# Weight loads ahead of SyncE's row waits, an out projection after unit 20, and keys spread first by diagonal blocks

**Profile.** One profiled execution on the slowest core, in us unless ns is written; L12 is line 12 of the kernel. 1 busy time (PEld: TensorE's weight loads), 2 busy tenths in 40 slices (PEclk: granted clock), 3 DMA queues, 4 the chain that ended last, 5 costly groups with the idle time before them and its releaser, 6 DMA issues.

```text
span 403.9 us, 6911 instructions; the slowest of 8 cores (397.3 to 403.9 us)
## 1 busy us (share of the span) xinstructions
PE 319.8 (79%) x2754; PEld 248.5 (62%) x2754; DVE 167.3 (41%) x360; ACT 118.7 (29%) x320; POOL 92.1 (23%) x148
## 2 busy tenths in 40 slices
PE   7999687778799888994964584387695898899996
PEld 6887467668696455653532341243582787588896
DVE  0757999799964111000000000000468645816101
ACT  1748586775403111001000000000242002334330
POOL 1911458587701000000000000000554101100000
PEclk9987996889999999998886988876987999999999
DMA  7938996999999699999999999999997000000000
GB/s 182 271 152 254 303 347 200 242 284 332 344 343 329 212 319 332 332 341 343 342 343 343 338 347 331 330 341 342 262 324 262 2 0 2 0 2 2 0 2 15
DMA packets 18059, 94.84 MB, mean 235 GB/s; under 512 B 4164, under 2 KB 5707, under 8 KB 9964
## 3 DMA queue, kind: packets, MB, share of 16 engines
q1 hardware_dynamic: 18028, 94.41, 72.1%
HBM read 94.20 MB, written 0.20 MB: 234 GB/s over the span
## 4 chain that ended last, share of the span: by engine, by line
PE 42%; DMA 18%; DVE 13%; issue 7%; ACT 3%; SPq 3%; POOL 1%; DVEq 0%; ACTq 0%; POOLq 0%
PE ps L1646 39%; DMA arena<-in_e_w 18%; DVE arena L1360 2%; SPq L621 2%; POOL arena L816 1%; ACT ps L1037 1%; PE ps L1927 1%; DVE arena L1352 1%; SPq L614 1%; PE ps L1655 1%; DVE arena L596 1%; DVE stats L1219 1%; ACT arena L1088 1%; ACT arena L923 1%; DVE arena L1516 0%
## 5 line engine op out<-in xcount | busy, mean ns | idle before, releaser
L1646 PE MATMUL ps<-arena 128*32 128x192 f32 (+15 forms) x1936 | 194.7, 410 | 59.5 <-issue 35.6
L1646 PEld LDWEIGHTS ps<-arena 128*32 128x32 f32 (+12 forms) x1936 | 135.3, 137 | 103.6 <-issue 89.8
L1480 DVE TENSOR_TENSOR arena<-ps,arena 128x48 f32<-128x48 f32 x32 | 6.7, 208 | 136.1 <-PE ps L1927 135.3
L1646 PE MATMUL ps<-arena,ident 128*128 128x196 f32 (+2 forms) x220 | 52.8, 395 | 13.0 <-POOL arena L816 8.6
L1646 PE MATMUL ps<-ident 128*128 128x128 f32 x438 | 57.1, 284 | 1.6 <-POOL ident L751 1.6
L1646 PEld LDWEIGHTS ps<-ident 128*128 128x128 f32 x438 | 53.5, 197 | 5.0 <-issue 3.1
L1646 PEld LDWEIGHTS ps<-arena,ident 128*128 128x128 f32 (+2 forms) x220 | 43.0, 218 | 19.9 <-POOL arena L816 11.0
L816 POOL TENSOR_TENSOR arena<-arena 128x784 f32<-128x784 f32 (+1 forms) x24 | 43.2, 1804 | 39.4 <-DMA arena<-bc_rows 17.0
L1088 ACT ACTIVATE arena<-arena 128x48 f32<-128x48 f32 x32 | 7.2, 243 | 136.1 <-DVE arena L1480 136.0
L1360 DVE TENSOR_TENSOR_SCAN arena<-ps,arena 128x784 f32<-128x784 f32 x23 | 40.9, 1782 | 4.4 <-ACT ps L1037 4.3
L1037 ACT ACTIVATE ps<-arena 128x192 f32<-128x192 f32 x92 | 33.2, 411 | 7.9 <-DVE arena L1360 7.9
(11 more groups left out here) (214 smaller groups left out, 197.0 us busy)
## 6 DMA issues: line engine op xcount, KB each, us to landing
arena<-in_e_w SPq DMA_DIRECT2D x63, 1152.0 KB, 26.5
arena<-bc_rows SPq DMA_DIRECT2D x8, 784.0 KB, 8.0
arena<-in_mlp_w SPq DMA_DIRECT2D x10, 576.0 KB, 9.9
arena<-in_e_w SPq DMA_DIRECT2D x2, 576.0 KB, 35.3
arena<-in_patches SPq DMA_DIRECT2D x2, 294.0 KB, 5.9
arena<-in_tok_w SPq DMA_DIRECT2D x2, 288.0 KB, 4.3
arena<-in_fwd_w_in SPq DMA_DIRECT2D x1, 576.0 KB
arena<-in_bwd_w_in SPq DMA_DIRECT2D x1, 576.0 KB
```

Source lines behind the costliest of these rows:

```text
L1646: return pe.matmul(dst, lhsT, rhs, start=start, stop=stop)
```

**Timings so far.**

| what | value |
|---|---|
| time, median of 3 runs | 403.3 us (402.56 to 405.59) |
| the profiled execution | 405.61 us, span of its slowest core 403.9 us |
| spans of the eight cores | 397.3 to 403.9 us |
| busy PE, DVE, ACT, POOL | 319.8, 167.3, 118.7, 92.1 us |
| chain that ended last | PE 42%, DMA 18%, DVE 13%, issue 7%, ACT 3%, SyncE's queue 3%, POOL 1% |
| weights of the experts | 63 loads of 1152 KB and two of 576 KB, on SyncE's queue |

**Computes.**

```python
# Mamba, for the forward and the backward direction
proj = einsum('bld,ed->ble', xconv, W_x); Bt, Ct = the two last parts of proj
def step(h, inp):
    u, d, b, c = inp
    h = exp(d[..., None] * A) * h + (d * u)[..., None] * b[:, None, :]
    return h, einsum('bdn,bn->bd', h, c)
y = (ys + xconv * D) * silu(z);  out = einsum('bld,ed->ble', y, W_out)
# 64 experts, each 192 -> 768 -> 192, one slot per expert and image
# attention
q, k, v = x @ in_w.T + in_b;  p = softmax(q @ k.T / sqrt(16));  out = (p @ v) @ out_w.T
```

**Patch.** There are three parts. SyncE gives out the whole of pairs 3 and 4, ahead of the waits for the second direction's rows, and puts the two loads of pair 5 between those waits. The second out projection of the backward direction comes after the sum of unit 20 instead of unit 19. In attention the keys are projected and copied ahead of the queries; the block-diagonal tile is zeroed by GpSimd beforehand, and only the diagonal blocks, 32 rows by 98 columns for each of the four images, are written, four operations on VectorE and two on GpSimd in place of four on each; all scores then wait for all six. The softmax maxima and subtractions take two banks at a time.

```diff
@@ -75,11 +75,12 @@
 POOL_WAITS = (1, 2)
 IN_SBUF = 7
 AT_Z_PE, AT_Z, AT_ZS = ((1, 6, 8), (10, 11, 13)), ((3, 8, 9), (11, 12, 15)), ((3, 8, 9), (14, 15, 17))
-AT_OUT_PE, AT_OUT_NEXT = 14, (17, 19)
+AT_OUT_PE, AT_OUT_NEXT = 14, (17, 20)
 
 
 WARM_START, WARM_TOKENS, WARM_TURNED, WARM_MOE, WARM_DISPATCH, WARM_EXPERTS, WARM_GROUP = 8, 14, 2, 32, 6, 3, 5
 WARM_WKV, WARM_SUMS, WARM_WO, WARM_MIX, WARM_ATTENTION, WARM_GATE = 11, 20, 8, 11, 17, 15
+DVE_KEYS, POOL_KEYS = ((0, 0), (0, 1), (0, 2), (1, 0)), ((1, 1), (1, 2))
 WARM_HEADS, WARM_MLP, WARM_TURN = 1, 2, 3
 
 
@@ -591,11 +592,14 @@
         def way(v, r):
             return v if r == 0 else v[:, ::-1]
 
-        def spread_keys(eng, n, c):
-
-            return eng.tensor_tensor(kblk[:, 2 * n + c, :].rearrange("p (h l) -> p h l", l=TOKENS),
-                                     kT[:, c, n * TOKENS:(n + 1) * TOKENS].unsqueeze(1).broadcast_to([CH, 6, TOKENS]),
-                                     kmask.unsqueeze(2).broadcast_to([CH, 6, TOKENS]), ALU.mult)
+        def spread_keys(eng, c, g):
+
+            some = slice(32 * g, 32 * g + 32)
+            dst = kblk[some].rearrange("p (n c) x -> p n c x", c=2)[:, :, c, 98 * g:98 * g + 98]\
+                .rearrange("p n (h l) -> p n h l", h=2)
+            src = steps_of(kT[some, c, :]).unsqueeze(2).broadcast_to([32, 2 * NT, 2, TOKENS])
+            mask = kmask[some, 2 * g:2 * g + 2].unsqueeze(1).unsqueeze(3).broadcast_to([32, 2 * NT, 2, TOKENS])
+            return eng.tensor_tensor(dst, src, mask, ALU.mult)
 
         def unit(at):
             s, u = divmod(at, UNITS)
@@ -671,15 +675,14 @@
             pair_load(1)
             pair_load(2)
             store_rows(1)
-            w1_load(3)
+            pair_load(3)
             fetch_rows(1, 0, 0)
-            w2_load(3)
+            pair_load(4)
             fetch_rows(1, 1, 0)
             fetch_rows(1, 0, 1)
-            w1_load(4)
+            w1_load(EARLY_SLOTS)
             fetch_rows(1, 1, 1)
-            w2_load(4)
-            pair_load(EARLY_SLOTS)
+            w2_load(EARLY_SLOTS)
             sp.wait_ge(scanned, IN_SBUF + 1)
             w1_load(EARLY_SLOTS + 1)
             s_z.wait_filled(sp, 2 * DC - 1)
@@ -903,9 +906,12 @@
             pool.wait_ge(residual_added, 1)
             pool.memset(ctxT[CH:CH + 1, 1, :], 1.0).then_inc(const_ready, 1)
 
-            s_qk.wait_taken(pool, 1)
-            for n in range(0, 2 * NT):
-                spread_keys(pool, n, 1).then_inc(pool_keys_spread, 1)
+            own.step(pool.memset(flat(kblk), 0.0))
+            own.wait()
+            pool.nop().then_inc(const_ready, 1)
+            s_qk.wait_taken(pool, 0)
+            for c, g in POOL_KEYS:
+                spread_keys(pool, c, g).then_inc(pool_keys_spread, 1)
             s_m2.wait_taken(pool, 0)
             pool.tensor_tensor(flat(h), flat(h), flat(x5), ALU.add).then_inc(residual_added, 1)
 
@@ -1147,8 +1153,8 @@
             act.activation(x5two[0:CH, 0, :].rearrange("p (i o l) -> p i o l", o=2, l=TOKENS),
                            steps_of(place(s_x5T, 0, CH)).unsqueeze(2).broadcast_to([CH, IMAGES, 2, TOKENS]),
                            ACT.Identity, bias=aff5[:, 1, 0:1], scale=aff5[:, 0, 0:1]).then_inc(x5two_ready[0], 1)
-            copy_out(s_qk, 0, flat(qT), place(s_qk, 0, CH, 2 * T))
-            copy_out(s_qk, 1, flat(kT), place(s_qk, 1, CH, 2 * T))
+            copy_out(s_qk, 0, flat(kT), place(s_qk, 0, CH, 2 * T))
+            copy_out(s_qk, 1, flat(qT), place(s_qk, 1, CH, 2 * T))
             once(x5, 2, once_normed)
             for i in range(NT):
                 s_sc.wait_taken(act, 2 * i + 1)
@@ -1558,18 +1564,18 @@
             TS(x5two[0:CH, 1, :].rearrange("p (i o l) -> p i o l", o=2, l=TOKENS),
                steps_of(place(s_x5T, 1, CH)).unsqueeze(2).broadcast_to([CH, IMAGES, 2, TOKENS]),
                aff5[:, 0, 1:2], aff5[:, 1, 1:2], ALU.mult, ALU.add).then_inc(x5two_ready[1], 1)
-            s_qk.wait_taken(dve, 1)
-            for n in range(2 * NT):
-                spread_keys(dve, n, 0).then_inc(dve_keys_spread, 1)
+            s_qk.wait_taken(dve, 0)
+            dve.wait_ge(const_ready, 6)
+            for c, g in DVE_KEYS:
+                spread_keys(dve, c, g).then_inc(dve_keys_spread, 1)
             vm = vmask.rearrange("p h d -> p (h d)").unsqueeze(1).broadcast_to([TILE, 2, D])
             for i in range(NT):
-                for b in range(2):
-                    s_sc.wait_filled(dve, 2 * i + b)
-                    ps = place(s_sc, 2 * i + b, PAIR, 6 * TOKENS).rearrange("p (h l) -> p h l", l=TOKENS)
-                    mx = smax[:, i, 6 * b:6 * b + 6]
-                    own.then(dve.tensor_reduce(mx, ps, AX.X, ALU.max))
-                    TT(prob[:, i, 6 * b:6 * b + 6, :], ps, mx.unsqueeze(2).broadcast_to([PAIR, 6, TOKENS]),
-                       ALU.subtract).then_inc(s_sc.taken["dve"], 1)
+                s_sc.wait_filled(dve, 2 * i + 1)
+                ps = two_banks(s_sc, 2 * i, 6 * TOKENS, PAIR).rearrange("p k (h l) -> p k h l", l=TOKENS)
+                mx = smax[:, i, :].rearrange("p (k h) -> p k h", k=2)
+                own.then(dve.tensor_reduce(mx, ps, AX.X, ALU.max))
+                TT(prob[:, i].rearrange("p (k h) l -> p k h l", k=2), ps,
+                   mx.unsqueeze(3).broadcast_to([PAIR, 2, 6, TOKENS]), ALU.subtract).then_inc(s_sc.taken["dve"], 2)
             for i in range(NT):
                 s_vb.wait_filled(dve, i)
                 TT(vblk[:, 2 * i:2 * i + 2, :], place(s_vb, i, TILE, 2 * D).rearrange("p (j n) -> p j n", j=2), vm,
@@ -2038,7 +2044,7 @@
                 s_qk.fill(pe, w)
                 for o in range(2):
                     for c in range(2):
-                        at = w * D + o * CH
+                        at = (1 - w) * D + o * CH
                         ins = mm(bank(s_qk.at[w], CH, o * T, (o + 1) * T), in_w[0:CH + c, c, at:at + CH],
                                  x5T[0:CH + c, c, :], c == 0, c == 1)
                 ins.then_inc(s_qk.filled, 1)
@@ -2054,9 +2060,10 @@
                 ins.then_inc(s_vb.filled, 1)
 
             def scores(i):
-                s_qk.wait_taken(pe, 0)
+                s_qk.wait_taken(pe, 1)
                 for c in range(2):
-                    pe.wait_ge(dve_keys_spread if c == 0 else pool_keys_spread, 2 * i + 2)
+                    pe.wait_ge(dve_keys_spread, len(DVE_KEYS))
+                    pe.wait_ge(pool_keys_spread, len(POOL_KEYS))
                     s_sc.fill(pe, 2 * i + c)
                     for j in range(2):
                         at = (2 * i + j) * TOKENS
```

**Effect.** Slower: a run takes 1.0% more time than it did.

The changed kernel takes 408.13 us, the median of 4 runs (406.82 to 409.06), beside 403.71 us for the kernel before: a ratio of 1.0101 with a 95% interval of 1.006 to 1.0142. It is slower by about 1%, above the predicted range.

What follows compares the result with a forecast made beforehand. The prediction took the experts, the longest stretch touched, as bound by the weights' stream at 338 GB/s. It summed 403.3 - 0 (weights' order) - 0.2 (out projection) - 0.5 (attention) = 402.6 us, range 400.4 to 405.2 us.

Steps and rivals of the forecast that it cites:

- attention's products and maxima: In attention, VectorE's four products of 392 elements were put at 3.2 us; paired maxima were to save some fixed cost.
- The step on the weights' order: Experts' weight stream: pairs 3 and 4 earlier fill the ring sooner, but the first refill stays at 132.09 us; 0 us.
- rows that queue behind weights: Backward rows behind three more weight loads, about 10 us, land near 74 us; three microseconds beyond that gives about 405 us.
- The out projection: End of the Mamba stage: TensorE sums unit 20 while it would wait for the gate; gain 0.2 us.
- Attention: Keys arrive one copy earlier, about 1.3 us; with slower products and paired maxima, net gain 0.5 us.
- the wait for all six blocks: In attention, scores now wait for all six key blocks; named without a size of its own.

**Why the prediction was wrong.**

The prediction was 402.6 us, within 1% of before, in a range of 400.4 to 405.2 us. Measured were 408.1 us, 1.0% slower. The main cause is a pair of costs that the prediction's sum set at nothing: GpSimd's new zeroing of the key tile, and row fetches that queue behind weights. With only these two put into the kernel before, it took 408.97 us beside 404.92 (ratio 1.0111); with the whole change it took 409.35 us (1.011) on the same chip; with both undone in the changed kernel, the ratio to before was 1.0009.

1. **The zeroing was left out of the sum.** The prediction priced attention's products and maxima, and said nothing of the zeroing that makes the diagonal blocks possible. It was added on GpSimd where that engine is idle, at 320.6 us, and takes 2.06 us. VectorE is at that moment normalising the rows for the channel mix that TensorE waits for: the first of its two operations took 986 ns instead of 376, and the second ran only after that. The direct cost is 0.6 us on every core (15.2 us instead of 14.6 from the statistics ahead of the channel mix to those ahead of attention).

   The Trainium skill, page "SBUF — State Buffer", section "Who interferes with whom", says that GpSimd and VectorE share one pair of ports, that a `tensor_scalar` can enter a mode that uses it, and that whoever comes second blocks until the first is done. The trace fits this: the stretched operation is a `tensor_scalar`, and it ends 0.1 us after the zeroing; whether it stood still or ran slowly in between, the trace doesn't tell.

2. **The delay was paid a second time, in TensorE's clock.** TensorE's idle gap ahead of the turn, the transposition of these rows, grew from 1.36 to 1.97 us. Before, the granted clock was 1.00 behind the gap; after, it was 0.57 over 4 us on the slowest core, most of that at the lower level of 1.2 GHz. Five of eight cores lost another 1.6 us. Over the four traces with the early zeroing and no further idle matmuls, the clock fell on 21 of 32 cores; with the gap of 1.36 us, over three traces, it fell on none of 24. With six more idle matmuls (nothing reads their results) in the gap and everything else of the change in place, the gap was 0.63 us, the clock stayed at 1.00, and the extra 1.6 us were gone on all cores. Holding the zeroing back to a place where VectorE had nothing to do removed both costs: 14.58 us on all cores.

3. **The step on the weights' order looked at the wrong fetch.** The step counted 0 us for loading pairs 3 and 4 earlier. It was right that a ring filled sooner gains nothing: the DMA share from 122 to 152 us fell from 0.88 to 0.71 and the stream began no sooner. The prediction named the danger, rows that queue behind weights, but priced it for the first B rows, with three more weight loads ahead of them. Only one of these stands ahead of that fetch, and its product started at 71.25 us without a wait for rows. The two loads of pair 4 stand ahead of the next fetches, so the upper B rows and the C rows came late: GpSimd waited a mean of 5.4 us for rows over the cores instead of 3.4 (8.1 instead of 1.3 on the slowest core, the extreme on both sides), and from the first backward fetch to the first refill the cores took 70.3 us on the mean instead of 68.9. With the old order alone put back this was 69.2 us. Over all traces it was 70.3 to 71.5 us in the five with the new order and 68.9 to 69.2 in the three with the old one, and the first refill, with which the weights' stream of the next 130 us sets in, came at 131.0 to 132.7 us on the mean of the cores instead of 130.1 to 130.5. A term of 0 should have been some 1.4 to 1.7 us, by the stretch.

   The Trainium skill, page "DMA: Bandwidth & Descriptors", section "Queues, rings and completion order", says that each DMA engine consumes one issuer's descriptors in the order of its ring. The trace agrees: between 55 and 95 us the median from issue to landing of a row fetch rose from 6.3 to 11.5 us on the slowest core, and from 7.1 to 9.3 us on the mean of the cores.

4. **The out projection: sized too high, by 0.2 us.** The prediction took 0.2 us for the sum of unit 20 made sooner. On the slowest core the last two gates of the Mamba stage start 7.41 us apart before (106.12 and 113.53 us) and after (106.44 and 113.85): unit 20 is summed sooner, but the work on GpSimd and VectorE sets the end.

5. **Attention: the pieces were right, the gain was not.** The keys came 1.34 us sooner, VectorE's four products took 3.40 us instead of 3.04, near the 3.2 us estimated, and the maxima and subtractions by two banks saved 0.37 us (3.11 us instead of 3.48). But the prediction named the wait for all six blocks and gave it no price: the first maxima now wait for the six blocks and then for two banks of scores, and VectorE sits idle for 1.34 us. From the statistics ahead of attention to its first context product the cores took 17.33 us instead of 17.24, where a gain of 0.5 us was forecast.

The time of a run is that of its slowest core, and the mean core loses less. In the two profiled executions it lost 1.4 and 1.6 us in the two stretches, and its span grew by only 1.7 us (400.6 to 402.3), as the first backward fetch came 0.9 us sooner in that execution and the work between the refill and the channel mix took some 0.5 us less; the medians are 4.4 us apart. On the chip where the two parts were put into the kernel before, the mean span over all runs was 400.2 us before, 404.0 with the two parts alone and 404.3 with the whole change. Not settled is how the loss divides: undoing the zeroing's place left a ratio of 1.0037, undoing the order 1.0033, on a chip on which the whole change itself was not run; elsewhere it measured 1.0101 and 1.011. Why some cores, three of eight in the first trace, kept their clock through the same gap of 1.97 us was not tried.

**What to carry to other kernels.**

Price every operation that a change adds, on an idle engine too: look in the timeline at what the neighbouring engines do in that very stretch, and put preparatory work where it doesn't hold up an engine on the critical path. Idle time of TensorE can cost more than itself: here a delay of 0.6 us cost 2.2 us on the cores where the clock fell behind the longer gap. When loads that nobody waits for are moved forward in one queue, check every later transfer behind them, not just the next one, against the moment its consumer needs it.

**What the runs showed of the hardware.**

An operation of VectorE on 98 x 192 elements in SBUF stretched from 376 to 986 ns beside a zeroing by GpSimd, and ended with it, while VectorE's operations on a few elements in the same 2 us kept their 0.16 us. With a gap of 1.36 us TensorE's granted clock behind it stayed at 1.00 on all cores (three traces); with one of 1.97 us it fell to 0.57 to 0.61 over the next 4 us on four, five, five and seven of eight cores (four traces). The same zeroing, moved 8 us later beside a working TensorE and an idle VectorE, cost nothing that showed.
